# A graph network kernel: K made from the gathered rows of h, Q in a stage of its own

## Chip, cores and metric

The kernel runs on one core of a Trainium2 chip. The metric is the device time of one launch in microseconds. The kernel before took 9518.22 us, the median of three runs (9517.51 to 9523.31).

## The reference, cut to what matters

A graph of 50,000 nodes and 50,000 edges (padded to 50,176 each) passes through four attention layers (`_L0_gnn_ref`), and then through two graph convolutions. One attention layer is

```python
for i in range(L):                       # L = 4
    Q = _ln(h @ Wq[i], gq[i], bq[i])     # one row of 48 per node
    K = _ln(h @ Wk[i], gk[i], bk[i])
    qi = Q[src]
    kj = K[dst]
    score = (qi * kj).sum(-1) + 0.1 * (edge_attr * qi[:, :RBF]).sum(-1) + logm[dst]
    smax = jax.ops.segment_max(score, src, num_segments=N)
    es = jnp.exp(jnp.minimum(score - smax[src], 20.0))
    denom = jax.ops.segment_sum(es, src, num_segments=N)
    alpha = es / (denom[src] + 1e-10)
    m = h[dst] @ Wm[i]
    aggi = jax.ops.segment_sum(alpha[:, None] * m, src, num_segments=N)
    z = jnp.concatenate([h, aggi], axis=-1) @ Wu[i]
    z = jnp.where(z > 0, z, 0.01 * z)
    h = _ln(h + z, go[i], bo[i])
```

`_ln` subtracts a row's mean and divides by the root of its variance plus 1e-5. Both K and h are wanted at `dst`, an index without order.

## The kernel before

Rows lie as 392 tiles of 128: partition p holds rows 392p to 392p + 391. Loops go by chunks of CH = 14 tiles, NCH = 28 chunks. The edges are sorted by `src` ahead of the layers, so that sums over `src` are scans along the rows; every node's place is the slot of its last edge. Semaphores order the engines by hand (`Chain` makes an engine wait for its own last instruction), and every stage ends with a barrier of all engines, so that the stages' times add up.

The main program (L2153 to L2178) sorts, builds the first h (`node_step("first", ...)`), and then runs for every layer `qk_step`, `edge_step`, `softmax_weights`, `segment_scan` and `node_step`; behind them come the convolutions (`conv_edges` and `node_step`), which need the edges sorted by `dst`. That second sort is spread over the layers as side work. Its ranks are made in `edge_step` of layers 0 and 1: per tile a one-hot on DVE (L1077), three bf16 products on TensorE (L1067, L1070, L1071) and a multiply-and-reduce on DVE (L1084) that waits for the first of them and releases the second. Its 784 scatters, one per tile and half (L1105), are POOL's beside the node, Q/K and scan stages; `QK_PART`, `SCAN_PART` and `NODE_PART` (L2159 to L2161) say which tiles go where.

`qk_step` (L1799) loads h by chunk, turns pairs of tiles on TensorE (L1865), copies them to SBUF on ScalarE (L1894), multiplies by Wq and Wk side by side (L1878; the weights have the mean already taken out, so that a product's squares give the variance), squares on ScalarE (L1905), sums on DVE (L1922) and scales from PSUM: Q into G (L1929), K into bufC (L1930). SP stores K (L1842) into the table `d_kh`, whose rows hold K and h side by side (2 x 48 floats), and only then loads the chunk four further on (L1829, `RING` = 4).

`edge_step` (L1955) first scans G backwards, so that every edge has its node's Q (L1199, 48 scans). Meanwhile POOL starts 392 indirect gathers of a row of `d_kh` for each edge (L1994, 384 bytes a row, 6 slots of a chunk). DVE makes the scores of a chunk with seven operations (L2025 to L2033), of which one multiplies the gathered K by gk (L2028), and ScalarE then copies the gathered h into G (L2008). In layers 0 and 1 DVE ranks the 14 tiles of a chunk before it scores it.

`node_step` (L1444) loads h and, in the layers, turns it (L1776) and multiplies it by the update's weights (L1791); DVE and ScalarE do the norms; SP stores the new h (L1495) into the h half of `d_kh`. POOL starts the part of the scatters.

## Time and profile before

| | |
|---|---|
| median of three runs | 9518.22 us (9517.51 to 9523.31) |
| the profiled execution | 9503.54 us |
| its span | 9501.8 us |
| instructions | 82513 |

How to read the profile: the page's first part gives busy time and share of the span for each engine. The view by stretches gives the same for a stretch between two times, with the mean granted clock of TensorE (1.00 is 2.4 GHz, 0.50 is 1.2 GHz), the mean busy share of the 16 DMA engines and what they moved; here each stretch is one stage. The view of one source line gives its instructions with shortest, median and longest duration in ns and their first and last start. The timeline lists single instructions. Starting a DMA on POOL counts as busy time there.

### The profile page before, as it was taken

The page shows a single profiled execution, that of the slowest core. Times are in us where ns is not written, and L with a number is a line of the kernel's source. Part 1 is how long each engine was busy: PE and PEld are TensorE (multiplying, and loading weights), DVE is VectorE, ACT ScalarE, POOL GpSimd, SP SyncE. Part 2 cuts the span into 40 slices and gives each one's busy share as a digit, 9 for nine tenths or more (in the row PEclk, how much of TensorE's full clock was granted, in tenths as well). Part 3 has the DMA queues.
Part 4 walks back from the last instruction along what each step waited for, and adds up shares of the span by engine and source line. Part 5 has one row for each costly group of instructions (what it writes and reads, how often), then busy time and mean ns, then how long its engine had stood idle before and what let it go on. Part 6 is the DMA issues. An engine that isn't in the chain of part 4 may idle for free. (4 is left out here: it accounts for less than half of the span.)

```text
span 9501.8 us, 82513 instructions
## 1 busy us (share of the span) xinstructions
PE 3574.5 (38%) x19037; PEld 2804.6 (30%) x19037; DVE 5015.5 (53%) x14083; ACT 1625.9 (17%) x2943; POOL 5760.1 (61%) x5515
## 2 busy tenths in 40 slices
PE   8861773930544255443640047200430003410044
PEld 3751552520521255213530037100430003410043
DVE  9865555366687746877563386535762111111133
ACT  1640111311300133002320024100220000100011
POOL 0771777730277676773767720574575776777676
PEclk9985775555576666766665566555665555555555
DMA  1441224215422134222432225221221112211132
GB/s 50 135 112 53 78 81 71 51 29 87 82 54 51 32 62 83 54 52 33 74 77 52 46 47 92 60 52 29 53 55 21 35 35 52 59 36 35 46 76 71
DMA packets 1643971, 559.58 MB, mean 59 GB/s; under 512 B 1534413, under 2 KB 1575330, under 8 KB 1641954
## 3 DMA queue, kind: packets, MB, share of 16 engines
q1 hardware_dynamic: 1467746, 388.81, 19.6%
q0 software_dynamic: 176000, 168.44, 8.0%
q14 instruction: 166, 1.36, 0.0%
q8 instruction: 59, 0.97, 0.0%
HBM read 387.07 MB, written 169.77 MB: 59 GB/s over the span
## 5 line engine op out<-in xcount | busy, mean ns | idle before, releaser
L1994 POOL DMA_INDIRECT hz<-k_h_rows,far_idx x1008 | 1064.7, 1056 | 307.1 <-issue 307.1
L1511 POOL DMA_INDIRECT bufA<-scanned_rows,end_idx x784 | 758.0, 967 | 274.9 <-issue 248.4
L1776 PE MATMUL psw<-ident,hz 128*98 128x128 f32 (+1 forms) x2352 | 459.2, 375 | 1116.4 <-DVEq L1559 1116.4
L1776 PEld LDWEIGHTS psw<-ident,hz 128*98 128x98 f32 (+1 forms) x2352 | 401.4, 181 | 1140.4 <-issue 1128.1
L1994 POOL DMA_INDIRECT bufA<-k_h_rows,far_idx x560 | 620.6, 1108 | 170.6 <-issue 170.6
L2113 DVE TENSOR_TENSOR_SCAN G<-same_prev,G 128x56 f32<-128x56 f32 x672 | 149.6, 305 | 960.1 <-ACT G L2092 960.1
L1105 POOL DMA_INDIRECT edges_by_dst<-pair,pos_i x392 | 390.4, 996 | 405.0 <-POOLq L104 277.0
L1708 ACT COPY xT<-psw 98x512 f32<-98x512 f32 (+3 forms) x672 | 325.3, 536 | 1676.5 <-PE psw L1776 1662.3
L861 POOL DMA_INDIRECT edges_by_src<-G,slot_i x392 | 388.2, 990 | 330.8 <-DVE slot_i L812 207.4
L1984 POOL DMA_INDIRECT bufC<-k_h_rows,first_end x4 | 3.9, 964 | 945.1 <-POOLq L104 945.1
L1105 POOL DMA_INDIRECT half_sorted<-pair,pos_i x392 | 436.2, 1113 | 187.6 <-issue 125.4
L1791 PE MATMUL psm<-wz,xT 98*128 98x96 f32 x3136 | 473.0, 322 | 99.4 <-ACT xT L1708 64.3
L1521 POOL DMA_INDIRECT x_rows<-bufC,node_i x392 | 401.3, 1024 | 164.6 <-issue 123.5
L1791 PEld LDWEIGHTS psm<-wz,xT 98*128 98x128 f32 x3136 | 462.9, 237 | 113.6 <-issue 112.6
L509 POOL DMA_INDIRECT slot_rows<-G,slot_i x392 | 405.1, 1033 | 146.7 <-issue 123.4
L2132 PE MATMUL psm<-ident,col 128*48 128x128 f32 x2 | 0.8, 410 | 1265.1 <-DVEq L2117 1265.1
L1070 PE MATMUL psm<-bufD,upto_b 128*128 128x256 bf16 x782 | 261.8, 335 | 500.2 <-DVE farf L1084 477.8
L1552 DVE TENSOR_TENSOR hz<-bufA,has 128x384 f32<-128x384 f32 x112 | 52.4, 508 | 751.0 <-DMA bufA<-scanned_rows,end_idx 751.0
L1291 PE MATMUL psm<-ident,col 128*1 128x128 f32 x16 | 4.1, 408 | 1131.0 <-DVEq L1258 1131.0
L2132 PEld LDWEIGHTS psm<-ident,col 128*48 128x48 f32 x2 | 0.2, 117 | 1265.4 <-DVEq L2117 1265.4
L2028 DVE TENSOR_TENSOR hz<-hz,gb 128x672 f32<-128x672 f32 x72 | 62.9, 873 | 532.8 <-DMA hz<-k_h_rows,far_idx 532.4
L1291 PEld LDWEIGHTS psm<-ident,col 128*1 128x1 f32 x16 | 1.4, 104 | 1132.6 <-DVEq L1258 1131.9
(454 smaller groups left out, 13117.3 us busy)
## 6 DMA issues: line engine op xcount, KB each, us to landing
k_h_rows<-bufC SPq DMA_DIRECT2D x224, 336.0 KB
hz<-k_h_rows SPq DMA_DIRECT2D x224, 336.0 KB
bufD<-edges_by_src SPq DMA_DIRECT2D x140, 280.0 KB
hz<-keys_by_tile SPq DMA_DIRECT2D x28, 896.0 KB
scanned_rows<-G SPq DMA_DIRECT2D x14, 1372.0 KB
hz<-k_h_rows,far_idx POOLq DMA_INDIRECT x1008
node_rows<-G SPq DMA_DIRECT2D x28, 574.0 KB
hz<-low_digits_by_tile SPq DMA_DIRECT2D x14, 896.0 KB
```

The lines of the kernel that those rows point to most:

```text
L509: pool.indirect_dma_start(d_slot[:, :], bass.IndirectOffsetOnAxis(ap=slot_i[:, at:at + 1], axis=0), slot_row[n % 2][:, t, :], None).then_i ...
L861: pool.indirect_dma_start(d_edges[:, :], bass.IndirectOffsetOnAxis(ap=slot_i[:, at:at + 1], axis=0), pay[:, b, t, :], None).then_inc(sc[b] ...
L1070: pe.matmul(behind, upto_b[:], pair_oh[:, (n - 1) % 4], **more)
L1105: pool.indirect_dma_start(table[:, :], bass.IndirectOffsetOnAxis(ap=pair_at[:, t:t + 1], axis=0), pair[:, t, :], None).then_inc(s["o_sc"], 16)
L1511: pool.indirect_dma_start(bufA[:, b, t, 0:HC], None, d_seg[:, :], bass.IndirectOffsetOnAxis(ap=end_idx[:, at:at + 1], axis=0)).then_inc(g[ ...
L1521: pool.indirect_dma_start(table_out[:, :], bass.IndirectOffsetOnAxis(ap=node_i[:, at:at + 1], axis=0), bufC[:, b, t, :], None).then_inc(st ...
L1708: act.copy(xT[0:KZ, q * 512:q * 512 + k * P], psw[0:KZ, q, 0:k * P]).then_inc(s["u_cp"], 1)
L1776: last = pe.transpose(psw[0:KZ, q, (t % 4) * P:(t % 4 + 1) * P], hz[:, b, t, 0:KZ], ident[:])
L1791: done = pe.matmul(psm[:, bank, at * 2 * H:(at + 1) * 2 * H], xT[0:KZ, t * P:(t + 1) * P], wz[0:KZ, :], start=True, stop=True)
L1994: pool.indirect_dma_start(landing[b][:, t, :], None, d_kh[:, :], far).then_inc(g[b], 16)
L2028: link(v.tensor_tensor(k_row, k_row, bcm(gb[:, 1, :]), ALU.mult))
L2113: v.tensor_tensor_scan(G[:, at, c], same_prev[:, at], G[:, at, c], before_it, ALU.mult, ALU.add).then_inc(s["k_scan"], 1)
```

## The change

Only h is kept in the gathered table (`d_h`, 48 floats a row). `qk_step` becomes `q_step`: Q alone, no stores, a loop written out in full, with loads of h that wait for the transposes of four chunks before, and three sets of PSUM banks. `edge_step` gathers h, turns it and multiplies it by `wk`, which gives for each row the product with Wk and, beside it, the same times gk; the squares of the first give the variance, and DVE scales the second. There are 8 landing slots of a chunk for 6. In layers 0 and 1 the ranks run one chunk ahead of the scores (DVE ranks chunk 0, then ranks n + 1 before it scores n), and TensorE's queue mixes one product of chunk n behind eight of the fourteen tiles of chunk n + 1. The copy of h into G for chunk n - 1 follows the squares of chunk n. Weights: `d_wqk` becomes `d_wq` and `d_wk`, made in the first-message stage with 28 stores for 16. The scatters are split anew. Scatters per stage: node of layer 0, 200 for 210; Q of layer 1, 152 for 142; node of layer 1, 170 for 200; Q of layer 2, 60 for 130; node of layer 2, 162 for 62; scan of layer 0, 40 as before.

```diff
@@ -131,9 +131,9 @@
-        d_kh = dram("k_h_rows", [NP, 2 * H])
-        d_h = d_kh[:, H:2 * H]
-        d_wqk = dram("weights_qk", [LAYERS, 2 * H + 1, 2, 2 * H])
+        d_h = dram("h_rows", [NP, H])
+        d_wq = dram("weights_q", [LAYERS, 2 * H + 1, 2 * H])
+        d_wk = dram("weights_k", [LAYERS, 2 * H + 1, 2, 2 * H])
...
+            link(v.tensor_tensor(w_kg, w_in[:, :, H:2 * H], gain_k, ALU.mult))
+            link(v.tensor_tensor(bias_kg, w_bias[:, :, H:2 * H], gain_k[0:1], ALU.mult))
...
-        def qk_step(layer, part=None):
+        def q_step(layer, part=None):
...
+                    sp.dma_start(wq[:], d_wq[layer]).then_inc(s["q_w"], 16)
+                    for n in range(NCH):
+                        if n >= RING:
+                            sp.wait_ge(s["q_tr"], n - RING + 1)
+                        sp.dma_start(h_rows(n).rearrange("p (t c) -> p t c", c=H), tiles(d_h)[:, n * CH:(n + 1) * CH, :]).then_inc(ld[n % RING], 16)
...
+                    for n in range(NCH):
+                        pe.wait_ge(s["q_cp"], n + 1)
+                        if n + 1 < NCH:
+                            turn(n + 1)
+                        if n >= 3:
+                            pe.wait_ge(s["q_read"], n - 2)
+                        for q, (u, k) in enumerate(PAIR_T):
+                            for at in range(u, u + k):
+                                done = pe.matmul(banks[n % 3][q][:, (at - u) * 2 * H:(at - u + 1) * 2 * H],
+                                                 pairs_of_rows(n)[:, at * P:(at + 1) * P], wq[:], start=True, stop=True)
+                            done.then_inc(s["q_mm"], 1)
...
+                    for n in range(NCH):
+                        if n + 1 < NCH:
+                            if n:
+                                act.wait_ge(s["q_mm"], 2 * n)
+                            copy(n + 1)
+                        for q in range(2):
+                            act.wait_ge(s["q_mm"], 2 * n + q + 1)
+                            act.activation(tmp2[:, tiles_of(q), 0:H], prod(n, q), ACT.Square).then_inc(s["q_sq"], 1)
+                        act.wait_ge(s["q_var"], n + 1)
+                        link(act.activation(root_of[n % 2], var_of, ACT.Sqrt, bias=eps[:], scale=1.0 / H))
+                        act.sem_inc(s["q_root"], 1)
                 @block.vector
...
+                    def sums(n):
+                        v.wait_ge(s["q_sq"], 2 * n + 2)
+                        if n:
+                            v.wait_ge(s["q_root"], n)
+                        link(v.tensor_reduce(var_of, tmp2[:, :, 0:H], AX.X, ALU.add))
                         v.sem_inc(s["q_var"], 1)
+                    def finish(n):
+                        root = root_of[n % 2]
+                        v.wait_ge(s["q_root"], n + 1)
+                        link(v.reciprocal(root, root))
+                        link(v.tensor_tensor(root, root, is_end[:, n * CH:(n + 1) * CH], ALU.mult))
+                        for q in range(2):
+                            rows = tiles_of(q)
+                            v.tensor_tensor(G[:, n * CH + rows.start:n * CH + rows.stop, 0:H], prod(n, q), bc(root[:, rows], H), ALU.mult).then_inc(s["q_chain"], 1)
+                        link.n += 2
+                        v.wait_ge(s["q_chain"], link.n)
                         v.sem_inc(s["q_read"], 1)
...
-        def edge_step(layer, table=None, half=None, digits=None):
+        def edge_step(layer, half=None):
...
+            SLOTS = 8
...
+                    def turn(n):
+                        landed(pe, n)
+                        for u in range(CH // 2):
+                            last = pe.transpose(turned[u // 4][:, (u % 4) * P:(u % 4 + 1) * P], flat_landing[n % SLOTS][:, 2 * H * u:2 * H * (u + 1)], ident[:])
+                        last.then_inc(s["e_tr"], 1)
+                    def product(n, t, k):
+                        if t == 0:
+                            pe.wait_ge(s["e_tcp"], n + 1)
+                            if n:
+                                pe.wait_ge(s["e_kread"], n)
+                        w = wk[:, :, :].rearrange("p a c -> p (a c)") if k == 2 else wk[:, t % 2, :]
+                        done = pe.matmul(psw[:, t // 5, (t % 5) * 2 * H:(t % 5 + k) * 2 * H],
+                                         pairs_of_rows(n)[:, t // 2 * P:(t // 2 + 1) * P], w, start=True, stop=True)
+                        if t + k in (5, 10, CH):
+                            done.then_inc(s["e_mm"], 1)
+                    first_q_products(pe, s)
+                    scan_carries(pe, s, H)
+                    pe.wait_ge(s["s_dve"], 3)
+                    pe.wait_ge(s["e_w"], 16 * (len(names) + 2))
+                    if half is not None:
+                        pairs_begin(pe, half)
+                        for t in range(CH):
+                            pairs_product(pe, s, t)
+                    for n in range(NCH):
+                        turn(n)
+                        left = list(groups)
+                        if half is not None and n + 1 < NCH:
+                            for t in range(CH):
+                                pairs_product(pe, s, (n + 1) * CH + t)
+                                if t >= 2 and t % 3:
+                                    product(n, *left.pop(0))
+                        for t, k in left:
+                            product(n, t, k)
...
+                    def keep(n):
+                        act.wait_ge(s["e_done"], n + 1 + START)
+                        act.copy(G[:, n * CH:(n + 1) * CH, 0:H], landing[n % SLOTS]).then_inc(s["e_cp"], 1)
                     for n in range(NCH):
+                        act.wait_ge(s["e_tr"], n + 1)
+                        for q, (u, k) in enumerate(PAIR_T):
+                            link(act.copy(pairs_of_rows(n)[0:2 * H, u * P:(u + k) * P], turned[q][:, 0:k * P]))
+                        act.sem_inc(s["e_tcp"], 1)
+                        for q, (t, k) in enumerate(FIVES):
+                            act.wait_ge(s["e_mm"], 3 * n + q + 1)
+                            act.activation(tmp2[:, t:t + k, 0:H], prod(q)[:, :, 0:H], ACT.Square).then_inc(s["e_sq"], 1)
+                        if n:
+                            keep(n - 1)
+                        act.wait_ge(s["e_var"], n + 1)
+                        act.activation(k_root, k_var, ACT.Sqrt, bias=eps[:], scale=1.0 / H).then_inc(s["e_root"], 1)
+                    keep(NCH - 1)
...
+                    def scores(n):
+                        at, b = slice(n * CH, (n + 1) * CH), n % 2
+                        q_row = tmp[:, :, H:2 * H]
+                        v.wait_ge(s["e_sq"], 3 * n + 3)
+                        link(v.tensor_reduce(k_var, tmp2[:, :, 0:H], AX.X, ALU.add))
+                        v.sem_inc(s["e_var"], 1)
                         link(v.tensor_tensor(q_row, G[:, at, 0:H], bcm(gb[:, 0, :]), ALU.mult))
                         link(v.tensor_tensor(q_row, q_row, bcm(gb[:, 2, :]), ALU.add))
+                        v.wait_ge(s["e_root"], n + 1)
+                        link(v.reciprocal(k_root, k_root))
+                        for q, (t, k) in enumerate(FIVES):
+                            link(v.tensor_tensor(k_row[:, t:t + k], prod(q)[:, :, H:2 * H], bc(k_root[:, t:t + k], H), ALU.mult))
+                        v.sem_inc(s["e_kread"], 1)
                         link(v.tensor_tensor(k_row, k_row, bcm(gb[:, 3, :]), ALU.add))
+                        v.wait_ge(ld[b], n // 2 * 16 + 16)
+                        link(v.scalar_tensor_tensor(k_row[:, :, 0:RBF], bufB[:, b, :, 0:RBF], 0.1, k_row[:, :, 0:RBF], ALU.mult, ALU.add))
                         link(v.tensor_tensor(tmp[:, :, 0:H], k_row, q_row, ALU.mult))
                         link(v.tensor_reduce(score[:, at], tmp[:, :, 0:H], AX.X, ALU.add))
                         v.sem_inc(s["e_done"], 1)
                     if half is not None:
+                        pairs_digits(v, s, half)
                         pairs_one_hot(v, s, 0)
                         pairs_one_hot(v, s, 1)
+                        for t in range(CH):
+                            pairs_rank(v, s, t)
                     for n in range(NCH):
+                        if half is not None and n + 1 < NCH:
+                            for t in range((n + 1) * CH, (n + 2) * CH):
                                 pairs_rank(v, s, t)
+                        scores(n)
                     if half is not None:
                         pairs_places(v, s, half)
...
         node_rows()
         first_messages()
         segment_scan(HC)
-        QK_PART = {1: (0, 250, NT), 2: (1, 200, 330)}
+        QK_PART = {1: (0, 240, NT), 2: (1, 170, 230)}
         SCAN_PART = {0: (0, 0, 40)}
-        NODE_PART = {0: (0, 40, 250), 1: (1, 0, 200), 2: (1, 330, NT)}
+        NODE_PART = {0: (0, 40, 240), 1: (1, 0, 170), 2: (1, 230, NT)}
         node_step("first", d_slot, d_h)
         for layer in range(LAYERS):
-            qk_step(layer, part=QK_PART.get(layer))
-            edge_step(layer, half=layer if layer < 2 else None, digits=layer if layer < 2 else None)
+            q_step(layer, part=QK_PART.get(layer))
+            edge_step(layer, half=layer if layer < 2 else None)
             softmax_weights()
             segment_scan(HC, part=SCAN_PART.get(layer))
             if layer < LAYERS - 1:
```

## Rows read from the trace of the kernel before

**Rows 1.** The page, first part: busy us (share of the span) x instructions.

```profile
PE 3574.5 (38%) x19037; PEld 2804.6 (30%) x19037; DVE 5015.5 (53%) x14083; ACT 1625.9 (17%) x2943; POOL 5760.1 (61%) x5515
```

**Rows 2.** Stretches: one stage each; first, Q/K, gather, node, and so on.

```profile
core 0: us, PE busy (x) PEld busy (x) DVE busy (x) ACT busy (x) POOL busy (x), PEclk, DMA share, GB/s
...
2118.40:2339.80 221.40, 0.00 (x0) 0.00 (x0) 161.25 (x400) 31.41 (x58) 0.00 (x0) 0.50 0.51 87
2340.20:2547.20 207.00, 150.23 (x644) 139.04 (x644) 125.43 (x309) 83.93 (x169) 0.00 (x0) 0.63 0.50 94
2547.50:3097.00 549.50, 230.75 (x1187) 100.20 (x1187) 448.85 (x1440) 21.93 (x32) 419.30 (x393) 0.68 0.23 51
...
3237.20:3526.50 289.30, 170.60 (x1176) 165.11 (x1176) 164.16 (x401) 108.45 (x226) 212.12 (x210) 0.72 0.41 68
3526.90:3734.90 208.00, 146.59 (x644) 135.78 (x644) 125.56 (x309) 83.52 (x169) 136.06 (x142) 0.66 0.51 94
...
4407.40:4686.50 279.10, 188.03 (x1176) 181.33 (x1176) 164.21 (x401) 108.77 (x226) 203.47 (x200) 0.70 0.46 70
...
4896.40:5452.00 555.60, 2.61 (x8) 1.44 (x8) 212.15 (x254) 21.94 (x32) 425.33 (x393) 0.50 0.23 50
...
5574.60:5798.80 224.20, 170.99 (x1176) 165.69 (x1176) 164.26 (x401) 108.55 (x226) 62.36 (x62) 0.80 0.52 87
...
7301.00:7879.70 578.70, 0.96 (x3) 0.34 (x3) 77.18 (x345) 21.07 (x28) 425.14 (x394) 0.50 0.14 34
```

**Rows 3.** Waits, Q/K stage, then first node stage: us in total, times, longest.

```profile
PE psm L1865 <- DMA hz<-k_h_rows: 32.5, 21, 3.6
...
DVE hz L1556 <- DMA hz<-slot_rows: 28.6, 24, 1.4
```

**Rows 4.** Timeline, Q/K stage of layer 0: start us, us, engine, line, shape, count.

```profile
2347.03 1.06 PE L1865 MATMUL psm<-ident,hz 128*96 128x128 f32 x4 [271.38 <-DMA hz<-k_h_rows]
...
2351.88 4.90 PE L1878 MATMUL psm<-wqk,xT 97*128 97x192 f32 x16
...
2361.08 0.60 PE L1865 MATMUL psm<-ident,hz 128*96 128x128 f32 x4
...
2364.92 1.42 ACT L1905 ACTIVATE tmp<-psm 128x480 f32<-128x480 f32 x3 [0.18 <-ACT xT L1894]
```

**Rows 5.** Timeline, node stage of layer 2, TensorE, products of 96 columns.

```profile
5589.95 3.34 PE L1791 MATMUL psm<-wz,xT 98*128 98x96 f32 x28 [0.90 <-ACT xT L1708]
```

**Rows 6.** DVE: one line (Q/K), one line and the timeline (gather stage, layer 0).

```profile
L1929 DVE TENSOR_TENSOR G<-psm,col x168: 358/408/410, 2359.0 to 5996.4; 128x240 f32 x104, 128x192 f32 x52, 128x240 f32<-128x240 f32 x8, 128x192 f32<-128x192 f32 x4
...
L2033 DVE TENSOR_REDUCE score<-tmps x28: 852/853/853, 2620.9 to 3092.0; 128x14 f32<-128x672 f32 x28
...
2630.30 0.85 DVE L2025 TENSOR_TENSOR tmps<-G,gb 128x672 f32<-128x672 f32 x1
...
2703.16 0.41 DVE L1084 CUSTOM_DVE_ANT_0 bufD<-psm,bufD 128x256 bf16<-128x256 f32 x1
...
2703.70 0.41 DVE L1084 CUSTOM_DVE_ANT_0 bufD<-psm,bufD 128x256 bf16<-128x256 f32 x1
...
2713.04 0.42 DVE L1084 CUSTOM_DVE_ANT_0 bufD<-psm,bufD 128x256 bf16<-128x256 f32 x1
...
2713.74 0.42 DVE L1084 CUSTOM_DVE_ANT_0 bufD<-psm,bufD 128x256 bf16<-128x256 f32 x1
```

**Rows 7.** Gather stage of layer 2: one of POOL's lines (min/median/max ns), then its end.

```profile
L1994 POOL DMA_INDIRECT bufA<-k_h_rows,far_idx x140: 940/945/1618, 4898.5 to 5403.1; - x140
...
5441.08 0.95 POOL L1994 DMA_INDIRECT hz<-k_h_rows,far_idx  x1 [0.30 <-issue]
5443.65 0.86 DVE L2028 TENSOR_TENSOR hz<-hz,gb 128x672 f32<-128x672 f32 x1 [12.81 <-DMA hz<-k_h_rows,far_idx]
...
5452.13 0.57 DVE L1251 TENSOR_TENSOR score<-score,logm 128x392 f32<-128x392 f32 x1 [4.17 <-PEq L110]
```

**Rows 8.** POOL's scatters in the node stage of layer 0.

```profile
L1105 POOL DMA_INDIRECT half_sorted<-pair,pos_i x210: 954/959/1345, 3237.9 to 3515.5; - x105
```

More of the change, by code:

```diff
@@ L891, in gnn_kernel @@
         bias_row = scratch(scanf, 0, 1, LAYERS, H)
+        gain_k = scratch(weight, 0, H, LAYERS, H)
+        w_kg = scratch(weight, LAYERS * H, H, LAYERS, H)
+        bias_kg = scratch(scanb, 0, 1, LAYERS, H)
         WEIGHTS = ["w_ld", "w_chain", "w_pe", "w_dve", "w_out"]
@@ L1855, in _ @@
                 def _(pe):
-                    groups = [(t, 2) for t in range(0, CH, 2) if t // 5 == (t + 1) // 5]
-                    groups += [(t, 1) for t in range(CH) if t // 5 != (t + 1 - t % 2 * 2) // 5]
-                    groups.sort()
-                    def turn(b, rounds):
-                        wait_apart(pe, ld[b], rounds)
+                    def turn(n):
+                        pe.wait_ge(ld[n % RING], n // RING * 16 + 16)
+                        if n:
+                            pe.wait_ge(s["q_cp"], n)
@@ new lines, in _, with turn @@
+                @block.tensor
+                def _(pe):
+                    groups = [(t, 2) for t in range(0, CH, 2) if t // 5 == (t + 1) // 5]
+                    groups += [(t, 1) for t in range(CH) if t // 5 != (t + 1 - t % 2 * 2) // 5]
+                    groups.sort()
+                    def turn(n):
+                        landed(pe, n)
[5 more added lines that the diff above has]
+                            pe.wait_ge(s["e_tcp"], n + 1)
+                            if n:
+                                pe.wait_ge(s["e_kread"], n)
[8 more added lines that the diff above has]
+                    pe.wait_ge(s["e_w"], 16 * (len(names) + 2))
+                    if half is not None:
+                        pairs_begin(pe, half)
+                        for t in range(CH):
+                            pairs_product(pe, s, t)
+                    for n in range(NCH):
+                        turn(n)
[7 more added lines that the diff above has]
+                            product(n, t, k)
```

271 lines of the change are left out of this document (90 added, 181 removed).

## The prediction

> **What bounds the kernel now.** Read the page first: no engine is full. POOL, which issues every indirect DMA, is the busiest at 61%, DVE has 53% [rows 1]. So the time is a sum of stages, one after the other between barriers, and each has its own limit. The stages are then read one by one [rows 2]. Three kinds are touched.
>
> The gather stage (layers 0 and 1 alike, 549.5 us; layers 2 and 3 alike, 555.6) is POOL's: 392 gathers of 0.945 us median with 0.30 us between them, first start 4898.5, last 5441.08 [rows 7]; that is 1.388 us each, 19 us a chunk of 14. In layers 0 and 1 DVE also ranks 392 tiles of the dst sort there, and its 448.9 busy us fit under the gathers with room to spare: it starts 3.5 chunks late, catches up, and then waits.
>
> The Q/K stage (207.0 and 208.0 us in layers 0 and 1, the others like them) is no engine's. In 165 us of it TensorE waited 32.5 us for loads of h [rows 3]; the load of chunk n+4 goes out only when chunk n's K is finished, so the latency round four chunks sets the period, about 6.6 us (185 of the 207 us over 28 chunks). TensorE's granted clock was 0.63 there [rows 2], between its levels of 1.2 and 2.4 GHz.
>
> The node stages (289.3, 279.1, 224.2) run beside 210, 200 and 62 scatters on POOL. In the first, 210 scatters from 3237.9 to 3515.5 [rows 8] run until 11 us before the stage ends: POOL ends it. The third is ended by its own chain of norms.
>
> **Q stage, layers 0, 2, 3.** Gone: the K half of every product, square, sum and scaling, 28 stores, the wait on DVE before a load (now on the transposes of n-4). Transposes stay: 7 a chunk, 1.06 us for four at the low clock, 0.60 at the high one [rows 4], so 1.9 or 1.1 us. Seven products of 96 columns in two passes each: 28 such passes took 3.34 us at the high clock [rows 5], so 14 take 1.7; at the low clock, twice that, 3.3 (above it lies 4.3, 14/16 of the 4.90 us that the 192-column group took [rows 4]; I take 3.3, since half the columns pass). TensorE thus needs 2.8 or 5.2 us a chunk. ScalarE has 83.9/28 = 3.0 us a chunk now [rows 2]; its three squares, 1.42 of that [rows 4], halve, so 2.3, and it waits for DVE's sum (0.85) and some 0.5 of hand-overs in between: a loop of 3.6 us. The period is 3.6 at the high clock, 5.2 at the low. The node stage, as densely busy (171 of 224 us), was granted 0.80 [rows 2]; by that I take 3.9. 28 of these are 109 us, and 16 us start and end it (the stage now has 22 beside its 28 periods, 5 of them the last store): **125 us**. That is 82 saved in each of three: **-246**. Ends: 28 x 3.6 + 12 = 113 and 28 x 5.2 + 16 = 162 us.
>
> **Q stage, layer 1.** It carries 152 scatters (142 before). At the 1.29 us that they take there (136.1 us busy for 142 is 0.96 each, plus 0.30 and a few longer gaps [rows 2]), 195 + 7 = 202 against 208: **-6**. POOL ends it, so nothing more of the shorter stage is seen here.
>
> **Gather stage, layers 0 and 1.** This is where the removed work goes. Removed: DVE's multiply by gk (0.86). Added on DVE per chunk: a sum of 672 elements (0.85 [rows 6]), a reciprocal (0.2), three scalings from PSUM (0.41, 0.41, 0.36 by the same shapes in the Q/K stage [rows 6]). The scores grow from 6.1 to **7.65 us**. Added on TensorE: 7 transposes and 8 products, which its queue mixes into the ranks of the next chunk, 8 of them behind 8 of the 14 tiles. A rank is a loop: DVE's reduction of tile t-1 releases two products, the next tile's product follows, and DVE takes it up. Now it turns every 0.54 us at the high clock (2703.16 to 2703.70) and every 0.70 at the low one (2713.04 to 2713.74) [rows 6]. 14 tiles took 8.5 us (the scores' last sum starts at 2620.9 and lasts 0.85, the next scores start at 2630.30 [rows 6]), so roughly half of them at each clock. A product of 192 columns behind a tile puts 0.31 or 0.61 us (4.90/8 [rows 4]) on TensorE in the loop. With three short products of 0.11 or 0.21 a tile lasts 0.68 or 1.25. The rank phase becomes 8 x 0.68 + 6 x 0.555 = 8.8 at the high clock, 8 x 1.25 + 6 x 0.70 = 14.2 at the low; at half and half 11.0 (the high one a little favoured, as TensorE is busier). Behind it DVE waits 0.8 us for the last product and its square. The cycle is 11.0 + 0.8 + 7.65 = **19.45 us**, above the gathers' 18.7. So DVE, which starts late, never catches up: the first scores, which start at 2615.7 now (5.2 us ahead of the sum at 2620.9), can start at 2615.7 + 2 (first transposes) + 11.8 = 2629.5, those of the 27th chunk end 7.65 + 26 x 19.45 later at 3142.9, the last ones need 2.5 + 7.65 more, and 4.2 us lead to the next stage as now (3092.0 + 0.85 to 3097.0): 3157 against 3097. **+60 for each layer, +120.** Ends: a cycle of 17.4 (+5, since gathers and the longer tail then end it) and of 23.1 (+158).
>
> **Gather stage, layers 2 and 3.** DVE and TensorE have slack in 19 us, so only the tail and POOL's pace count. Tail now: last gather 5441.08, its multiply 5443.65, next stage 5452.13 [rows 7], 11.1 us. After: 2.6 to landing, transposes 1.9, copies 1.2, products 4.9 at the low clock, square 0.7, DVE 7.65, 4.2: 23.1, so +12. Pace: gathers mean 425.3/393 = 1.082 us against 0.945 for an undisturbed one, 54 us a stage; I put a quarter of it to the scans ahead, the rest to the five two-input DVE operations of a chunk, 0.29 us each. One is gone: -8. **+4 each, +8.** That the gathered row shrinks from 384 to 192 bytes takes nothing off: the convolution's gathers of 192-byte rows keep POOL busy for 425.1/394 = 1.079 us each [rows 2].
>
> The Trainium skill ("SBUF — State Buffer", Who interferes with whom) says that a DVE instruction with two SBUF inputs contends with a GpSimd instruction that reads SBUF, and that the loser is blocked for the whole instruction. The trace agrees in kind: 1.618 us is the longest gather against 0.940. By the rule at its full 0.86 us per removed operation the saving would be 24 us a stage instead of 8, and the time some 30 us lower, which is inside my range.
>
> **Node stages.** The store of h changes from 192-byte pieces to whole partition rows; the loads keep 192-byte pieces, as they land in a strided tile. First stage: DVE waited 28.6 us for loads behind those stores [rows 3]; half of it, **-15** (0 to -28). Layer 0: 200 scatters for 210 at (3515.5 - 3237.9)/209 = 1.328 us: **-13**. Layer 1: 170 for 200: POOL side 224 + 12 = 236, the norms' side 224 and more beside scatters; 241 for 279: **-38**. Layer 2: 162 for 62: POOL side 214 + 12, 227 for 224: **+3**.
>
> The Trainium skill ("DMA: Bandwidth & Descriptors", Specifications) asks for at least 512 bytes for a transfer at line rate. The Q stage's loads go from 192 to 2,688 bytes, but the 0.50 DMA share there [rows 2] says that bytes were not its limit, so the sum takes nothing for it.
>
> The two weight tensors bring 12 more stores, a load and two DVE operations in the first-message stage; POOL's gathers cover them, and uncovered they would cost about 6 us.
>
> **Sum.** -15 - 246 - 6 + 120 + 8 - 13 - 38 + 3 = -187. The profiled execution took 9503.5 us (span 9501.8), the median of the runs is 14.7 above it. 9503.5 - 187 + 14.7 = **9331 us**.
>
> **Rivals.**
> (a) The rank loop hides the products in TensorE's own waits, at the high clock: gathers still end layers 0 and 1, +5 each. For it: TensorE is busy for only 230.8 of 549.5 us there [rows 2]; against it: at the low clock a tile's own three products already fill its 0.70 us. 9331 - 110 = **9221**.
> (b) The Q stage stays on the low clock, as 0.63 suggests against my 0.80: 162 us each, +111: **9442**.
> (c) Slower: a mixed-in product delays both tiles of the loop, so that each of 8 tiles pays the full 1.45 + 0.62 = 2.07 us: phase 20.8, cycle 29.2, (29.2 - 19.45) x 27 = +263 a layer: **9857**. The change loses from a cycle of 19.45 + 187/54 = 22.9 us on.
> (d) It doesn't do what it says: the Q stage keeps a hidden wait and saves 30 us instead of 82 each: 9331 + 156 = 9487.
>
> **How the numbers follow.** Forecast 0.58 (its own range 9270 to 9395), (a) 0.18, (b) 0.14, (c) 0.05, (d) 0.05. The range 9205 to 9450 takes in (a) and (b) and leaves out the rest. This kernel's measurement can tell about 0.2% (19 us) from no change. Faster: 0.93; within: 0.02; slower: 0.05.
>
> **What would show it.** Right: Q stages near 125 us without waits for loads; gather stages of layers 0 and 1 near 610 us with POOL finished some 70 us before the end, or held back, and DVE never waiting for a landing; layers 2 and 3 within 5 us of 555. Wrong: a rank phase near 9 us (a), Q-stage periods above 5 us (b), a cycle above 23 us (c). A slower scatter beside denser norms would lengthen the node stages.

## The result, and the profile after

The changed kernel took 9233.08 us, median of 4 runs (9228.86 to 9238.70), beside 9520.76 for the kernel before in the same measurement (9517.51 to 9531.05): a ratio of 0.9696, 95% interval 0.9680 to 0.9713, 288 us less. The forecast was 9331 us, 98 us higher.

The page's first part, answering to [rows 1]:

```profile
PE 3839.5 (42%) x21389; PEld 3104.8 (34%) x21389; DVE 4952.2 (54%) x13861; ACT 1789.8 (19%) x3503; POOL 5702.3 (62%) x5515
```

The stretches, one stage each (first node; Q, gather, node of layers 0, 1 and 2), answering to [rows 2]:

```profile
2124.70:2345.20 220.50, 0.00 (x0) 0.00 (x0) 161.36 (x400) 31.40 (x58) 0.00 (x0) 0.50 0.36 88
2345.70:2458.50 112.80, 77.62 (x588) 73.59 (x588) 62.92 (x141) 61.01 (x141) 0.00 (x0) 0.86 0.30 87
2458.70:3056.30 597.60, 308.50 (x1831) 212.38 (x1831) 501.64 (x1552) 84.11 (x200) 407.92 (x393) 0.74 0.19 31
3195.90:3472.40 276.50, 173.13 (x1176) 166.98 (x1176) 164.34 (x401) 108.45 (x226) 203.32 (x200) 0.73 0.30 71
3472.70:3673.40 200.70, 75.70 (x588) 71.64 (x588) 62.98 (x141) 60.89 (x141) 146.04 (x152) 0.71 0.19 50
3673.80:4268.30 594.50, 308.28 (x1831) 212.07 (x1831) 499.26 (x1546) 84.11 (x200) 405.57 (x393) 0.74 0.19 31
4390.70:4626.20 235.50, 176.98 (x1176) 171.02 (x1176) 164.44 (x401) 108.77 (x226) 172.41 (x170) 0.78 0.41 83
4626.40:4738.50 112.10, 75.67 (x588) 71.62 (x588) 62.97 (x141) 60.89 (x141) 57.64 (x60) 0.88 0.46 88
4738.60:5281.20 542.60, 192.74 (x652) 164.03 (x652) 251.10 (x366) 87.00 (x200) 402.93 (x393) 0.50 0.20 33
5403.50:5628.00 224.50, 172.10 (x1176) 165.89 (x1176) 164.24 (x401) 108.44 (x226) 165.51 (x162) 0.80 0.39 87
```

Stage by stage, in us (the same view, layer 3 and before included):

| stage | before | after | difference | forecast |
|---|---|---|---|---|
| first node | 221.4 | 220.5 | -0.9 | -15 |
| Q, layers 0 / 2 / 3 | 207.0 / 209.1 / 205.9 | 112.8 / 112.1 / 110.7 | -94 / -97 / -95 | -82 each |
| Q, layer 1 | 208.0 | 200.7 | -7 | -6 |
| gather, layers 0 / 1 | 549.5 / 549.8 | 597.6 / 594.5 | +48 / +45 | +60 each |
| gather, layers 2 / 3 | 555.6 / 555.4 | 542.6 / 542.6 | -13 / -13 | +4 each |
| node, layers 0 / 1 / 2 | 289.3 / 279.1 / 224.2 | 276.5 / 235.5 / 224.5 | -13 / -44 / 0 | -13 / -38 / +3 |

The differences sum to -284 us. The profiled execution took 9231.4 us (span 9229.7), 272 less than the one of before, so the stages that aren't listed are 12 us longer in it. Of these 6 lie ahead of the first listed stage, 5.6 of them ahead of the first-message stage too, in code that the change doesn't touch; the first-message stage itself, with its 12 more stores, is 566.7 us for 566.1. As the medians stand 1.6 and 17 us above the profiled executions, the medians differ by 288.

Three readings carry the rest.

**The Q stage** has a period of 3.55 us a chunk (3.50 to 3.58 by layer; in layer 0 the first transpose starts at 2350.7 and the last at 2447.4, and the periods here are this distance over 27), at a granted clock near the high level from 20 us into the stage on (stretches below). TensorE's only wait for a load is the first:

```profile
PE psm L1866 <- DMA hz<-h_rows: 268.8, 1, 268.8
```

**The gather stage of layers 0 and 1** is DVE's and TensorE's, as forecast. One cycle in the timeline of layer 0, from a sum of squares to the next:

```profile
2786.07 0.85 DVE L2073 TENSOR_REDUCE digf<-tmp 128x14 f32<-128x672 f32 x1 [0.64 <-ACT tmp L2055]
...
2793.16 0.85 DVE L2086 TENSOR_REDUCE score<-tmps 128x14 f32<-128x672 f32 x1
...
2804.51 0.42 DVE L1097 CUSTOM_DVE_ANT_0 bufD<-psm,bufD 128x256 bf16<-128x256 f32 x1
2805.58 0.86 DVE L2073 TENSOR_REDUCE digf<-tmp 128x14 f32<-128x672 f32 x1 [0.64 <-ACT tmp L2055]
```

Means over the 26 chunks that have ranks behind them: scores 7.89 us, rank phase 10.63, wait for the square 0.64, cycle 19.16 (19.12 in layer 1). POOL's last gather starts at 2986.0, 70 us ahead of the stage's end.

**The gather stage of layers 2 and 3** got shorter though its tail grew. The gathers' starts run from 4740.7 to 5260.9, 520.2 us for 542.6 before, so 22.3 us less; that is 1.330 us from one start to the next (their pace, from here on) against 1.388. The tail from the last gather's start to the softmax is 20.5 us against 11.1 [rows 7]. The timeline of one chunk of layer 2 shows what sets that pace (start, length; POOL lines are gathers):

```profile
5001.46 0.86 DVE L2075 TENSOR_TENSOR tmps<-G,gb 128x672 f32<-128x672 f32 x1 [0.15 <-DVE digf L2073]
5002.07 1.07 POOL L1992 DMA_INDIRECT hz<-h_rows,far_idx  x1 [0.31 <-issue]
...
5003.44 0.95 POOL L1992 DMA_INDIRECT hz<-h_rows,far_idx  x1 [0.30 <-issue]
5003.52 1.24 DVE L2080 TENSOR_TENSOR tmps<-psw,digf 128x240 f32<-128x240 f32 x3
5004.70 0.94 POOL L1992 DMA_INDIRECT hz<-h_rows,far_idx  x1 [0.30 <-issue]
5004.91 0.86 DVE L2082 TENSOR_TENSOR tmps<-tmps,gb 128x672 f32<-128x672 f32 x1 [0.15 <-DVE tmps L2080]
5005.81 0.74 DVE L2084 SCALAR_TENSOR_TENSOR tmps<-bufD,tmps 128x560 f32<-128x560 f32 x1
5005.94 1.43 POOL L1992 DMA_INDIRECT hz<-h_rows,far_idx  x1 [0.30 <-issue]
5006.58 0.86 DVE L2085 TENSOR_TENSOR tmps<-tmps 128x672 f32<-128x672 f32 x1
5007.48 0.85 DVE L2086 TENSOR_REDUCE score<-tmps 128x14 f32<-128x672 f32 x1
5007.68 0.95 POOL L1992 DMA_INDIRECT hz<-h_rows,far_idx  x1 [0.30 <-issue]
```

The gather at 5005.94 starts while L2084, with two SBUF inputs, runs until 5006.55, and ends at 5007.37, 0.82 us after it. The one at 5002.07 starts while L2075 runs until 5002.32 and ends at 5003.14, again 0.82 later. The one at 5004.70 starts 0.21 us ahead of L2082 and isn't touched, nor is the one at 5007.68, beside a reduction with one input. Over all gathers of layers 2 and 3: 115 start with over 0.125 us of such an operation left, and 113 of them end 0.815 to 0.822 us after its end. The rest, but for 48 that meet the scans, take at most 0.96, and among them are some 50 a stage that start beside a reduction with one input. So **a gather is held only by what runs when it starts**. A gather that meets nothing takes 0.945 us, as it did in the kernel before with its rows of 384 bytes [rows 7]. The rule was read first off the traces of the runs with one operation more, below.

### The profile page after: what moved, and what is told of

The parts are those of the page before. It is cut to its first block and busy times, and to the rows that moved or that the text cites. A ratio compares the mean times of both kernels' runs of the same rounds, so it can differ in the third digit from the quotient of the medians.

```text
span 9229.7 us, 84174 instructions
## 1 busy us (share of the span) xinstructions
PE 3839.5 (42%) x21389; PEld 3104.8 (34%) x21389; DVE 4952.2 (54%) x13861; ACT 1789.8 (19%) x3503; POOL 5702.3 (62%) x5515
## 5 line engine op out<-in xcount | busy, mean ns | idle before, releaser
L1992 POOL DMA_INDIRECT bufA<-h_rows,far_idx x896 | 945.1, 1055 | 273.2 <-issue 273.2
L1992 POOL DMA_INDIRECT hz<-h_rows,far_idx x672 | 670.3, 998 | 204.9 <-issue 204.9
L2015 PE MATMUL psw<-wk,xT 97*128 97x192 f32 (+1 forms) x1792 | 530.9, 439 | 94.0 <-ACTq L2052 66.0
L2015 PEld LDWEIGHTS psw<-wk,xT 97*128 97x128 f32 x1792 | 427.4, 286 | 131.0 <-ACTq L2052 89.1
L2073 DVE TENSOR_REDUCE digf<-tmp 128x14 f32<-128x672 f32 x112 | 95.6, 853 | 565.9 <-ACT tmp L2055 565.8
L1097 DVE CUSTOM_DVE_ANT_0 bufD<-psm,bufD 128x256 bf16<-128x256 f32 x784 | 330.8, 422 | 76.4 <-PE psm L1080 64.1
```

Source lines behind the costliest of these rows:

```text
L1097: v.tensor_tensor_reduce(out=pair_junk[:, n % 2], in0=ps[n % 2][:, 0:256], in1=pair_oh[:, n % 4], scale=1.0, scalar=0.0, op0=ALU.mult, op1 ...
L1992: pool.indirect_dma_start(landing[n % SLOTS][:, t, :], None, d_h[:, :], bass.IndirectOffsetOnAxis(ap=far_idx[:, at:at + 1], axis=0)).then_ ...
L2015: done = pe.matmul(psw[:, t // 5, (t % 5) * 2 * H:(t % 5 + k) * 2 * H], pairs_of_rows(n)[:, t // 2 * P:(t // 2 + 1) * P], w, start=True, s ...
```

## Experiments

Times are medians, ratios are against the kernel before in the same measurement; lines are those of the changed kernel, with a few lines' shift.

### What the gathers' pace answers to

One operation more per chunk in layers 2 and 3, with two SBUF inputs:

```diff
                         v.sem_inc(s["e_kread"], 1)
                         link(v.tensor_tensor(k_row, k_row, bcm(gb[:, 3, :]), ALU.add))
+                        if half is None:
+                            link(v.tensor_tensor(tmp2[:, :, H:2 * H], k_row, bcm(gb[:, 3, :]), ALU.mult))
```

> The changed kernel with one VectorE operation more per chunk in the gather stages of layers 2 and 3: an SBUF-by-SBUF multiply of 672 elements whose result nothing reads, in the place of the one that the change removed. The computation itself is whole. Theory (the gathers are slowed by VectorE operations with two SBUF inputs, each for its whole length): the pace of the gathers goes from 1.330 back to about 1.385 us, each of the two stages becomes 22 us longer (542.6 to about 565), the time about 44 us. My prediction's price (0.29 us for such an operation): 8 us a stage, 16 in all. Rival (the 192-byte rows, or the lighter row written by each gather, made the pace faster): the pace stays at 1.33 and only the tail grows, by 0.9 us a stage.

9251.26 us, ratio 0.9719 (0.9702 to 0.9735). Pace 1.363 and 1.362 us; layer 2's stage is 556.8 us:

```profile
4734.30:5291.10 556.80, 192.60 (x652) 163.87 (x652) 275.06 (x394) 86.86 (x200) 416.31 (x393) 0.50 0.20 32
```

Neither number was met: the added operation costs 13 us of pace (and 1.3 of tail), not the 22 that the whole change had given back, and more than my 8. The theory in its first form, every such operation for its whole length, is false. So is the rival: the pace moved with the row size unchanged.

The same with a source in PSUM:

```diff
+                            if half is None:
+                                link(v.tensor_tensor(tmp2[:, t:t + k, H:2 * H], prod(q)[:, :, H:2 * H], bc(k_root[:, t:t + k], H), ALU.mult))
```

> The changed kernel with the three scalings of K out of PSUM done twice in the gather stages of layers 2 and 3, the second time into a buffer that nothing reads. The computation itself is whole. VectorE gets about 1.2 us more work per chunk, more than the 0.86 us of the other run, but its large input is in PSUM. Theory (only two SBUF inputs slow the gathers): the pace stays at 1.330 us, and each stage grows by the tail alone, about 1.2 us. Rival (any VectorE work of this length slows them, or the writes do): the pace goes to about 1.39 to 1.41 us, and each stage grows by 22 to 32 us.

9231.74 us, ratio 0.9700 (0.9684 to 0.9716); pace 1.330, so it costs the tail alone. Layer 2's stage is 544.1:

```profile
4730.20:5274.30 544.10, 192.69 (x652) 163.96 (x652) 283.94 (x450) 87.02 (x200) 403.18 (x393) 0.50 0.20 33
```

With these two and the changed kernel's own trace the rule of the start was found, and put to the test with more work at a chosen moment:

```diff
                         v.sem_inc(s["e_done"], 1)
+                        if half is None:
+                            link(v.tensor_reduce(k_var[:, 0:11], tmp[:, 0:11, 0:H], AX.X, ALU.add))
+                            link(v.tensor_tensor(tmp2[:, :, H:2 * H], k_row, bcm(gb[:, 3, :]), ALU.mult))
```

> The changed kernel with the SBUF-by-SBUF multiply of 672 elements added again per chunk in the gather stages of layers 2 and 3, now behind the reduction of the scores and behind a filler (a reduction of 528 elements, one input). Nothing reads either result; the computation is whole. Reading of the three traces so far: a gather is held only if an operation with two SBUF inputs is running at the moment it starts, and then ends 0.82 us after that operation's end. By the times of a chunk in the changed kernel's trace the added multiply starts some 0.15 us after a gather's start and ends 0.25 us before the next, so it meets no start. Theory (this rule): the pace of the gathers stays at 1.330 us and the stages at 543 us, though VectorE has 1.5 us more work per chunk. Rival (each such operation costs its own share, 13.3 us a stage as in the run before, or its full 0.86 us, 24 us a stage): the stages become 556 or 567 us and the time 26 to 48 us longer.

9234.08 us, ratio 0.9702 (0.9686 to 0.9718), the changed kernel's time. In its timeline the added multiply (L2090) stands between two starts:

```profile
5004.74 0.70 DVE L2089 TENSOR_REDUCE digf<-tmps 128x11 f32<-128x528 f32 x1 [0.15 <-DVE score L2086]
...
5005.18 0.94 POOL L1992 DMA_INDIRECT hz<-h_rows,far_idx  x1 [0.30 <-issue]
5005.47 0.86 DVE L2090 TENSOR_TENSOR tmp<-tmps,gb 128x672 f32<-128x672 f32 x1
5006.42 0.94 POOL L1992 DMA_INDIRECT hz<-h_rows,far_idx  x1 [0.30 <-issue]
```

The pace is 1.336 us, which makes 2 us a stage more than forecast, and the tail is 1.3 us longer, so the stage is 546.0:

```profile
4734.10:5280.10 546.00, 192.69 (x652) 163.97 (x652) 294.76 (x422) 86.99 (x200) 405.07 (x393) 0.50 0.20 33
```

As many gathers are held as without it, 58 for 57, and 2 of them by the added multiply. The same operation that cost 13 us of pace in one place costs 2 here.

### Where the cycle of layers 0 and 1 comes from

```diff
                                 pairs_product(pe, s, (n + 1) * CH + t)
-                                if t >= 2 and t % 3:
-                                    product(n, *left.pop(0))
```

> The changed kernel with the eight products of K taken out from between the rank loop's products: in layers 0 and 1 they all follow the 14 tiles of the next chunk. Theory (a mixed-in product puts its own length into the rank loop): the rank phase falls from 10.6 to 8.8 us, while the wait for the square in front of the scores grows from 0.6 to 8 products of 0.3 to 0.6 us and a square, 3.5 to 5.5 us; the cycle goes from 19.1 to 20.3 to 22.5 us, each of the two stages becomes 30 to 90 us longer. Rival (the rank phase is long for another reason: the squares and copies on ScalarE, the clock): the rank phase stays near 10.6 us, and the cycle grows by the whole wait, to 22 to 24.5 us, 80 to 140 us a stage.

9245.20 us, ratio 0.9711 (0.9695 to 0.9727). The rank phase is 8.86 us, near the 8.8 of the kernel before, and the wait for the square 2.69 for 0.64; the cycle is 19.43, layer 0's stage 606.2. The mechanism holds: the mixed-in products put 1.8 us into the rank phase. But outside of it they cost 2.05 us, less than the 3 or more that was expected, so the mixing gains only 0.3 us a cycle, 8 a stage.

bk left out, by which the output doesn't change but for rounding:

```diff
-                        link(v.tensor_tensor(k_row, k_row, bcm(gb[:, 3, :]), ALU.add))
```

> The changed kernel without the addition of bk to K in the gather stages (all four layers). The score's term bk times Q is the same for all edges of a source node, so it falls out of the softmax over them, and the output is the same but for rounding. Layers 0 and 1 (VectorE's and TensorE's cycle of 19.1 us is their limit): 0.89 us less in each of 27 cycles, 24 us less a stage, 594 to 597 becomes about 571. Layers 2 and 3, by the rule of the start (a gather is held only by what runs when it starts): the next operation moves into the place of the removed one and is met by the same gather, so the pace stays at 1.330 us and the stage loses 0.9 us at its tail. Sum: 50 us, 9183. Rivals for layers 2 and 3: my price of 0.29 us an operation, 8 us less each; the whole operation, 24 us less each (9135).

9173.47 us, ratio 0.9642 (0.9626 to 0.9658), 60 us less. Cycle 18.21 us, layer 0's stage 573.2: 24 less, as computed. Layers 2 and 3 lost 4.0 and 2.8 us: pace 1.322 and 1.326. That is neither the 0.9 forecast by the rule of the start nor the 8 or 24 of the rivals. The rule isn't contradicted (of the gathers that started during such an operation, 44 for 57 are left in layer 2), but the forecast from it missed by 2 to 3 us, since it took the meetings as unchanged.

The second half's ranks spread over two layers (7 tiles a chunk in each, the counts kept in `base_hi` between them):

```diff
...
+        RANKS = {0: (0, 0, NT), 1: (1, 0, NT // 2), 2: (1, NT // 2, NT)}
-        QK_PART = {1: (0, 240, NT), 2: (1, 170, 230)}
+        QK_PART = {1: (0, 240, NT), 2: (1, 150, 196), 3: (1, 350, NT)}
-        NODE_PART = {0: (0, 40, 240), 1: (1, 0, 170), 2: (1, 230, NT)}
+        NODE_PART = {0: (0, 40, 240), 1: (1, 0, 150), 2: (1, 196, 350)}
...
+            edge_step(layer, RANKS.get(layer))
```

> The changed kernel with the second half of the dst sort's ranks spread over the gather stages of layers 1 and 2 (7 tiles a chunk in each, the running counts saved between them) and the shares of its scatters moved accordingly (layer 1's stages 150 of them, layer 2's 200, layer 3's Q stage 42). The computation is whole. Theory (layer 1's gather stage is long because ranks and scores follow one another on VectorE in a cycle of 19.1 us above the gathers' 18.6): with 7 tiles the cycle falls to about 15 us, the gathers end both stages, layer 1 at about 545 (from 594), layer 2 stays at 543 to 548, the node stage of layer 1 falls from 235 to about 224: 9233 - 60 = 9173. Rival (the two-input operations beside the ranks, or the later start of the first scores, hold the stage long anyway): layer 1 above 570, layer 2 grows by as much as layer 1 loses, total above 9210.

9177.38 us, ratio 0.9644 (0.9628 to 0.9660). Layer 1's gather stage is 548.6, layer 2's 543.8: the gathers end both. Fewer ranks a chunk relieve TensorE as well as DVE; but taking one DVE operation of 0.89 us out of the cycle, as above, shortened it by 0.95. Together the two show that the long stage was ranks and scores one after the other on DVE.

### The Q stage: loads, or the work on K

In the kernel before, SP's loads wait for the transposes alone (K and its stores stay):

```diff
...
+                    for n in range(NCH + 2):
+                        if n + RING < NCH:
+                            sp.wait_ge(s["q_tr"], n + 1)
+                            load(n + RING, n % RING)
+                        if n >= 2:
+                            sp.wait_ge(s["q_done"], n - 1 + START)
+                            sp.dma_start(tiles(d_kh)[:, (n - 2) * CH:(n - 1) * CH, 0:H], bufC[:, n % 2]).then_inc(st[n % 2], 16)
```

> The kernel before with one edit in the Q/K stage: SyncE issues the load of chunk n+4 when chunk n has been transposed and not when its K is finished. All products, sums and stores of K stay. My step (the latency of the load round the ring of four sets the period of 6.6 us): each of the Q/K stages without many scatters beside it falls from 207 us to what the next limit gives, 28 x 5 to 5.5 us and 16, about 160 to 170 us, and TensorE no longer waits for loads; layer 1 stays. Rival (the chain of square, sum, root and scaling between ScalarE and VectorE, or TensorE at its low clock, is the limit, and the load waits are slack inside of it): 195 to 207 us, with the waits for loads gone and others in their place.

9463.89 us, ratio 0.9944 (0.9928 to 0.9961). The waits for loads are gone, but the period is 6.07 us, from 6.62, and the stage 193 us: the rival's case. The stretch of layer 0:

```profile
2346.60:2539.80 193.20, 134.24 (x644) 117.34 (x644) 124.00 (x308) 78.40 (x168) 0.00 (x0) 0.76 0.54 100
```

Its waits name the next limit close behind, the chain through DVE's sums and scalings of Q and K, for which ScalarE's root and TensorE's products (for a free PSUM bank) wait:

```profile
ACT col L1902 <- DVEq L1918: 65.0, 23, 3.1
...
PE psm L1873 <- DVEq L1926: 14.0, 11, 2.1
```

The other way round, the changed kernel with the coupled loads:

```diff
                         if n >= RING:
-                            sp.wait_ge(s["q_tr"], n - RING + 1)
+                            sp.wait_ge(s["q_read"], n - RING + 1)
```

> The changed kernel with one edit in the Q stage: SyncE's load of chunk n+4 waits until VectorE is through with chunk n, as in the kernel before, and not only until TensorE has transposed it. The computation is whole. Theory (after the run with the early loads, in which the period fell only from 6.62 to 6.07 us: the coupling is a side matter, and it is VectorE's and ScalarE's work on K whose removal shortened the stage): the period stays near 3.55 us and the stage within 5 us of 112. Rival (a load takes longer than the ring can hide at this shorter period): four chunks are 14.2 us, less two chunks between transposing and finishing leaves 7 us for a load; if it takes more, TensorE waits and the period goes above 4 us, the stage above 125.

9360.50 us, ratio 0.9832 (0.9816 to 0.9849): 127 us more than the changed kernel, 45 in each of three stages. The theory that the coupling is a side matter fell. Its stage of layer 0, whole and then in stretches:

```profile
2343.80:2501.80 158.00, 119.65 (x588) 113.97 (x588) 62.91 (x141) 63.22 (x141) 0.00 (x0) 0.58 0.22 62
...
2343.80:2363.80 20.00, 12.62 (x70) 11.89 (x70) 4.60 (x7) 6.99 (x16) 0.00 (x0) 0.60 0.21 71
2363.80:2403.80 40.00, 28.22 (x154) 27.45 (x155) 15.94 (x36) 16.29 (x37) 0.00 (x0) 0.71 0.26 70
2403.80:2443.80 40.00, 32.12 (x155) 30.64 (x154) 16.93 (x40) 16.88 (x38) 0.00 (x0) 0.54 0.23 62
2443.80:2501.80 58.00, 46.68 (x213) 43.99 (x212) 25.44 (x59) 23.05 (x52) 0.00 (x0) 0.50 0.19 53
```

And the changed kernel's own stage, in stretches:

```profile
2345.70:2365.70 20.00, 13.54 (x64) 12.90 (x64) 4.46 (x7) 6.61 (x15) 0.00 (x0) 0.50 0.42 125
2365.70:2405.70 40.00, 30.32 (x243) 28.92 (x243) 24.25 (x56) 24.70 (x58) 0.00 (x0) 0.95 0.36 103
2405.70:2458.50 52.80, 33.76 (x285) 31.76 (x283) 34.22 (x79) 29.71 (x70) 0.00 (x0) 0.94 0.22 59
```

With the coupled loads TensorE does the same 588 products and transposes in 119.65 busy us against 77.62, and is idle for 38 us against 35. It would be wrong to book the 42 us as the price of the clock. The coupled stage does 155 instructions in 40 us at 0.71 and 154 in 40 us at 0.54, so its pace hardly answers to the clock: slower products fill waits that are there anyway. The next two lines are two chunks each, from transpose to transpose: the changed kernel while it still had the low clock, and layer 3 of the coupled one in the only such window that had the full clock.

```profile
2353.89:2362.74 8.85, 8.85 (x42) 8.73 (x43) 0.85 (x1) 3.81 (x8) 0.00 (x0) 0.50 0.38 110
...
5732.78:5742.33 9.55, 4.95 (x45) 4.68 (x43) 4.82 (x11) 5.03 (x12) 0.00 (x0) 1.00 0.12 36
```

So two chunks take 8.85 us at the low clock and 6.91 at the high one with free loads, and 10.7 and 9.55 with coupled ones. By an estimate from these four, the low clock without the coupling would cost 28 x 0.97 = 27 us of the 45, the coupling at the full clock 28 x 1.32 = 37; the two overlap, and neither was run by itself. What the coupling puts in the way is read from the transposes of chunks 14 and 16:

```profile
2419.71 1.06 PE L1866 MATMUL psm<-ident,hz 128*96 128x128 f32 x4 [1.55 <-issue]
...
2430.34 1.06 PE L1866 MATMUL psm<-ident,hz 128*96 128x128 f32 x4 [1.52 <-issue]
```

DVE is through with chunk 12, and the load of chunk 16 goes out, 7.6 us after chunk 14's first transpose (in the program DVE finishes a chunk only behind the sum of the next one, and that one's products stand behind these transposes). The transposes of chunk 16 follow 3.0 us later: 10.6 us for two chunks. So the stage is as long as the rival said, but a load needs no 7 us: what is longer is the way from transposing to finishing, 18.2 us here (chunk 12 from 2409.1 to 2427.3) and over three chunks, where the rival allowed two. How the coupling brings the clock down wasn't tried by itself.

### A version that beats both

The split, without bk, the sort's digits made ahead of the scan:

> The two gains together: the ranks of the second half spread over layers 1 and 2, bk left out (it falls out of the softmax, so the output stays), and the digits of the sort made ahead of the scan of the first ends. From the split's 9177: layer 0 loses 25 us (its cycle of ranks and scores 19.1 to 18.2 us) and about 2 for the digits; layers 1, 2 and 3 are ended by the gathers and lose 1 to 4 us each at the tail and by other starts met. Theory (the limits of the stages are independent of each other): 9141 (9135 to 9150). Rival (the two gains overlap, since in layer 1 each removes the same wait, and something else ends the stages): 9155 or more.

9144.23 us (5 runs, 9139.15 to 9150.17), ratio 0.9604 (0.9591 to 0.9618). That is near the 9141 expected. The single gains of 60 and 56 us don't add up in full (89), and weren't expected to: in layer 1, where the gathers now end the stage, leaving out bk no longer saves its 24 us. Then one operation more:

```diff
+                        if half is None:
+                            link(v.tensor_reduce(k_var[:, 0:5], k_row[:, 0:5, :], AX.X, ALU.add))
                         link(v.tensor_tensor(tmp[:, :, 0:H], k_row, q_row, ALU.mult))
```

> The kernel split_no_bk with a filler of about 0.40 us (a reduction of 240 elements, one input, its result unused) ahead of the multiply of K and Q in layer 3's gather stage alone. In the run without bk a gather started 0.24 to 0.38 us after that multiply's start in every chunk and was held 0.35 to 0.48 us. Theory (only an operation with two SBUF inputs that runs at the start holds a gather): with the multiply 0.43 us later the gather starts ahead of it and the next after its end, so these holds are gone: the gathers' pace in layer 3 falls from 1.326 or so to about 1.30, the stage loses 8 to 12 us less 0.4 at its tail, although VectorE has more work; in all some 10 us below the other run. Rival (the hold depends on how much two-input work there is, not on when it starts): the stage stays or grows by 0.4 us.

9136.85 us (9131.93 to 9142.58), ratio 0.9596 (0.9582 to 0.9609). The ranges of the two kernels' runs overlap, so the verdict rests on layer 3's stage, the only one with the filler: 538.2 to 527.9 us, its pace 1.321 to 1.294, while layers 0 to 2 kept theirs within 0.001 us.

```profile
5651.80:6190.00 538.20, 192.60 (x652) 163.93 (x652) 227.52 (x338) 86.88 (x200) 399.35 (x393) 0.50 0.22 34
...
5661.60:6189.50 527.90, 192.72 (x652) 164.03 (x652) 238.38 (x366) 87.02 (x200) 388.64 (x393) 0.50 0.22 34
```

Without the filler (a chunk of layer 3; L2091 is the multiply):

```profile
6007.23 0.74 DVE L2090 SCALAR_TENSOR_TENSOR tmps<-bufD,tmps 128x560 f32<-128x560 f32 x1 [0.15 <-DVE tmps L2087]
6008.01 0.86 DVE L2091 TENSOR_TENSOR tmps<-tmps 128x672 f32<-128x672 f32 x1
6008.39 1.30 POOL L1997 DMA_INDIRECT bufA<-h_rows,far_idx  x1 [0.30 <-issue]
```

With it (L2092 is the filler, L2093 the multiply):

```profile
6008.73 0.74 DVE L2090 SCALAR_TENSOR_TENSOR tmps<-bufD,tmps 128x560 f32<-128x560 f32 x1 [0.15 <-DVE tmps L2087]
6009.51 0.41 DVE L2092 TENSOR_REDUCE digf<-tmps 128x5 f32<-128x240 f32 x1
6009.76 0.94 POOL L1997 DMA_INDIRECT bufA<-h_rows,far_idx  x1 [0.30 <-issue]
6009.95 0.86 DVE L2093 TENSOR_TENSOR tmps<-tmps 128x672 f32<-128x672 f32 x1
```

A useless operation of 0.41 us on DVE makes the stage 10 us shorter, since the gather starts 0.19 us ahead of the multiply and not 0.38 behind its start.

## Why the prediction was right or wrong

**What bounds the kernel.** The sum of stages held, and each stage has the engine for its limit that was named. For the Q/K stage "the latency round four chunks sets the period" holds for the kernel before by a hair: without it the period falls by 0.55 us, to that of the chain of sums, roots and scalings. That both had to go is what the two runs with moved loads show: work on K gone alone gives 5.23 us, the coupling gone alone 6.07, both 3.55.

**Q stages, -82 each; measured -94 to -97.** The mechanism was right, the term "by that I take 3.9" was mis-sized: the clock was taken from the node stage (0.80) and was 0.94 to 0.95 once the stage ran. The high-clock period of 3.6 us and its stage of 113 us are what came (3.46 us a chunk at 1.00). This is 40 of the 98 us. The low-clock period of 5.2 us, on which rival (b) rests, was too long: at 0.50 the changed kernel took 4.43 us a chunk. That the coupled loads brought 5.23 us and 158 is no confirmation of (b), since there the loads' path sets the pace.

**Gather, layers 0 and 1, +60 each; measured +48 and +45.** Right in mechanism. The rank phase was 10.63 us for 11.0, the scores 7.89 for 7.65, the cycle 19.16 for 19.45 (8 us of the difference), and the first scores started 78 us into the stage for 82. Rival (a), with 9 us of rank phase, is excluded; so is (c). The forecast's upper end of a cycle of 23.1 isn't the sum of its own terms (14.2 + 0.8 + 7.65 = 22.65); nothing hangs on it.

**Gather, layers 2 and 3, +4 each; measured -13.** The tail was near (+9.4 for +12). The step that failed is the price of the removed operation, 0.29 us: "one is gone: -8" was -22.3. That price spread the gathers' excess evenly over the operations (and over five of them, where the kernel before has six: L2025, L2026, L2028, L2029, L2031 and L2032). They stand back to back there, and in its layer 2 88 gathers start in one and lose 40 us; after, 57 lose 17. By what happens at a gather's start, one operation was worth 2 us (the placed one), 2 to 4 (bk's), 13 (the added one) or, with the order around it, 22 (gk's), according to which starts it meets.

The Trainium skill ("SBUF — State Buffer", Who interferes with whom) says that VectorE and GpSimd share a pair of ports under an exclusive lock, that whoever issues first gets it for the whole instruction while the other is blocked (said there of VectorE's 2-port modes), and that the order of issue decides who blocks. The trace agrees that the order decides. It differs in the other direction: 105 of VectorE's 112 operations with two SBUF inputs of 672 elements in layer 2 start during a gather, and they take the same 0.86 us as alone. The 24 us a stage that the prediction estimated from the whole length is near the 22.3 by luck: a held gather lost 0.46 us on average before (40 us over 88) and 0.30 after (17 over 57), not 0.86.

**First node stage, -15; measured -1.** "Half of it" was wrong: DVE's waits for loads are as long as before [rows 3], though the stores are now whole rows:

```profile
DVE hz L1569 <- DMA hz<-slot_rows: 28.9, 24, 1.4
```

That the loads stand behind the stores' small pieces is thereby excluded; what sets the waits stays open. In this stage too the load of a chunk waits until the chunk four before it is finished (`u_done`), and freeing it was not tried.

**Node stages and Q of layer 1** came within 6 us (-13, -44, 0 and -7 for -13, -38, +3 and -6); scatters at 1.33 us are the right currency for moved side work.

The four misses are +40 (Q), +34 (gather, 2 and 3), +27 (gather, 0 and 1) and -14 (first node); with 10 from the node stages and Q of layer 1 they make the 97 us between -187 and -284. Two things that the forecast doesn't have cancel: the other stages' 12 us, and the median standing 1.6 us above the profiled execution where 14.7 was taken.

## What to carry to other kernels

Where indirect DMAs set the pace, look in the timeline at what VectorE runs at each one's start: keep operations with two SBUF inputs off these moments, by order, by a source in PSUM, or by a filler; counting them isn't enough. Where a stage's loads are released late, follow the path from the release round to the next one at both clocks; a busy time that grows with a lower clock is no loss while it fills waits. Work moved under an idle engine is free only until the sum of what shares that engine passes the pacemaker's period; then move the other tenant (here the ranks) to where there is room.

## What was unexpected of the hardware

- A gather of 0.945 us that starts while a VectorE operation with two SBUF inputs runs, with over 0.125 us of it left, ends 0.82 us after that operation's end (113 of 115 in layers 2 and 3 of the changed kernel); an operation that starts after the gather has no effect on it, nor has one with one SBUF input or a PSUM source (pace 1.330 with 1.2 us of these a chunk added).
- A scan holds a gather as well: 24 in each stage of layers 2 and 3 lose 14 us together and end 0.75 us after the scan. So the quarter of the excess that the prediction gave to the scans stands.
- The same Q stage runs at a granted clock of 0.94, or falls to 0.50, by when its loads are released, at nearly equal idle time of TensorE (35 and 38 us). The stage with the lower clock is 45 us longer, but its pace is nearly the same at 0.71 as at 0.54.
